# First attention's context products: 128x128 weights with zero blocks, or 64x64 tiles, in a five-stage transformer kernel

### What is the reference?

```python
qkv = jnp.einsum('bsh,hf->bsf', x, wqkv).reshape(b, s, 3, H, D)
q, k, v = (qkv[:, :, 0], qkv[:, :, 1], qkv[:, :, 2])
q = rope_alternate(q, pos)
k = rope_alternate(k, pos)
q = q / jnp.sqrt(jnp.float32(D)).astype(q.dtype)
logits = jnp.einsum('bqhd,bkhd->bhqk', q, k)
probs = jax.nn.softmax(logits + causal, axis=-1)
ctx = jnp.einsum('bhqk,bkhd->bqhd', probs, v).reshape(b, s, H * D)
return jnp.einsum('bsf,fh->bsh', ctx, wo)
```

### What was edited?

The value buffers lose their zero blocks: `vb` keeps for each head pair only 64 columns, with the first head's values in rows 0 to 63 and the second's in rows 64 to 127. Each product of `context` becomes two, one for each head h. Its weights are the 64x64 block in rows `half(h)`, its moving operand the same rows of `prT`, and it writes partitions `half(h)` of the same bank and columns as before. So one uses rows and columns 0 to 63 of the array, the other rows and columns 64 to 127. The two zeroings of `vb` are gone, and the two waits on `a_zero` count two less.

```diff
-        vb = [sb(f"v{k}", [P, 2, HEADS // 2, 2, HD0]) for k in range(2)]
+        vb = [sb(f"v{k}", [P, 2, HEADS // 2, HD0]) for k in range(2)]
...
-                sp.wait_ge(a_zero, 4)
+                sp.wait_ge(a_zero, 2)
...
                 pool.memset(kpad[:, :, :, :], 0.0).then_inc(a_zero, 1)
-                for t in vb:
-                    pool.memset(t[:, :, :, :, :], 0.0).then_inc(a_zero, 1)
                 pool.memset(xT[:, :, N:], 0.0).then_inc(a_zero, 1)
...
                     for j in range(4):
                         for s in range(2):
-                            mm = pe.matmul(banks[3 * g][:, j * P + S * s:j * P + S * s + S],
-                                           vb[p % 2][:, s, 4 * g + j, :, :], prT[:, 4 * g + j, half(s)],
-                                           start=True, stop=True)
+                            for h in range(2):
+                                mm = pe.matmul(banks[3 * g][half(h), j * P + S * s:j * P + S * s + S],
+                                               vb[p % 2][half(h), s, 4 * g + j, :], prT[half(h), 4 * g + j, half(s)],
+                                               start=True, stop=True)
                     mm.then_inc(a_c_ready, 1)
...
-                            last = act.activation(vb[i % 2][half(h), s, 4 * ch:4 * ch + 4, h, :], bank[half(s), :, h, :],
+                            last = act.activation(vb[i % 2][half(h), s, 4 * ch:4 * ch + 4, :], bank[half(s), :, h, :],
                                                   ACT.Copy)
...
-                        act.wait_ge(a_zero, 3)
+                        act.wait_ge(a_zero, 1)
```

### What did one profiled run look like?

How to read it: one execution, slowest core, us unless ns; L and a number is a source line. 1 busy time by engine, 2 the same in 40 slices (tenths; PEclk the granted TensorE clock), 3 DMA queues, 4 the chain that set the end, 5 groups by cost and what they waited for, 6 DMA issues and landing times. The chain is left out here.

```text
span 1591.9 us, 30625 instructions
## 1 busy us (share of the span) xinstructions
PE 1466.7 (92%) x10597; PEld 1302.3 (82%) x10597; DVE 921.2 (58%) x1796; ACT 673.0 (42%) x1393; POOL 644.0 (40%) x483
## 2 busy tenths in 40 slices
PE   5899999999699999999748999999998999899987
PEld 4799989998699999999647888888885788777776
DVE  5543444443688888433566777777775422366645
ACT  3365545654566665333223333333332211133364
POOL 3344554444777775000214555555545000122223
PEclk9999999998799999999659999999995999999989
DMA  6233443337444446000246555554326000021001
GB/s 225 68 114 112 146 147 130 104 132 258 173 159 160 160 159 227 1 1 1 109 146 205 134 134 132 134 133 92 71 35 187 0 1 1 18 71 31 2 7 47
DMA packets 105027, 165.87 MB, mean 104 GB/s; under 512 B 21017, under 2 KB 75266, under 8 KB 103726
## 3 DMA queue, kind: packets, MB, share of 16 engines
q1 hardware_dynamic: 91246, 145.00, 26.4%
q0 software_dynamic: 13632, 18.91, 7.0%
HBM read 120.52 MB, written 45.36 MB: 104 GB/s over the span
## 5 line engine op out<-in xcount | busy, mean ns | idle before, releaser
L940 DVE TENSOR_TENSOR hl<-hf,hh 128x256 fp32r<-128x256 f32 x152 | 127.1, 836 | 0.2
L746 PE MATMUL bank<-ring,x_hi 128*128 x284 | 120.3, 424 | 6.6 <-DVE x_lo L1528 6.6
L974 DVE TENSOR_TENSOR hf<-bank,ge 128x256 f32<-128x256 f32 x152 | 64.0, 421 | 103.2 <-ACT ge L916 101.5
L916 ACT ACTIVATE ge<-bank 128x256 f32<-128x256 f32 x152 | 58.2, 383 | 151.4 <-PE bank L748 151.3
L401 POOL TENSOR_TENSOR e_lo<-e_raw,e_hi 128x512 fp32r<-128x512 f32 x48 | 60.5, 1284 | 145.6 <-ACT e_hi L621 145.6
L748 PE MATMUL bank<-ring,x_lo 128*128 x284 | 113.0, 398 | 0.0
L747 PE MATMUL bank<-ring,x_hi 128*128 x284 | 112.8, 397 | 0.0
L1477 ACT ACTIVATE x_hi<-bank 128x256 fp32r<-128x256 f32 x71 | 27.2, 383 | 198.3 <-PE bank L1421 190.1
L379 POOL TENSOR_TENSOR qk<-rc,rs 128x512 f32<-128x512 f32 x64 | 81.1, 1278 | 68.1 <-DVE rs L686 66.8
L746 PE MATMUL bank<-xgh,w0h 128*128 128x256 f32 x304 | 87.7, 289 | 19.8 <-DVE xgl L987 12.4
L1337 POOL DMA_INDIRECT m_sums_even<-x_y,m_ids x36 | 62.4, 1734 | 79.8 <-DVE x_weight L1536 54.4
(11 more groups left out here) (395 smaller groups left out, 4608.2 us busy)
## 6 DMA issues: line engine op xcount, KB each, us to landing
ring<-m_split SPq DMA_DIRECT2D x8, 3072.0 KB, 10.9
m_split<-e_hi SPq DMA_DIRECT2D x48, 256.0 KB, 3.4
m_split<-e_lo SPq DMA_DIRECT2D x48, 256.0 KB, 3.7
w0s<-in_c_Wi SPq DMA_DIRECT2D x11, 1024.0 KB, 7.0
w1s<-in_c_Wi SPq DMA_DIRECT2D x11, 1024.0 KB, 6.7
w2s<-in_c_Wo SPq DMA_DIRECT2D x11, 1024.0 KB, 5.6
wsub<-in_c_wT SPq DMA_DIRECT2D x32, 256.0 KB, 3.1
e_raw<-in_m_guT SPq DMA_DIRECT2D x32, 256.0 KB, 4.3
```

Of the source, the lines that this page charges most:

```text
L746: pe.matmul(out, w[0], x[0], start=start, stop=False)
L916: act.activation(ge[f % 2][:, :], banks[f % 2][:, 0:SW], ACT.Gelu_apprx_tanh).then_inc(b_ge, 1)
L940: dve.tensor_tensor(hl[m % LAG][:, :], hf[m % 2][:, :], hh[m % LAG][:, :].bitcast(F32), ALU.subtract).then_inc(b_hl, 1)
L974: dve.tensor_tensor(hf[f % 2][:, :], banks[2 + f % 2][:, 0:SW], ge[f % 2][:, :], ALU.mult).then_inc(b_hf, 1)
```

### What were the times without the change?

| | |
|---|---|
| median of 3 runs | 1595.17 us (1594.68 to 1597.4) |
| profiled execution | 1593.95 us |
| its span, first to last instruction | 1591.9 us |
| mean granted TensorE clock | 0.951 |
| busy: PE, PEld | 1466.7 us (92%), 1302.3 us (82%) |
| busy: DVE, ACT, POOL | 921.2 us (58%), 673.0 us (42%), 644.0 us (40%) |
| records on TensorE | 10597 |

### Faster or slower?

The kernel now needs 1.5% less time.

The changed kernel takes 1570.91 us (median of 4 runs, 1569.44 to 1572.15), the kernel before 1595.29 (4 runs, 1594.68 to 1597.4): ratio 0.9846, 95% interval 0.9832 to 0.986. That is 24.4 us faster; forecast were 24.7. The profiled execution took 1570.6 us with a span of 1568.5.

A forecast was written before the change was run, and what follows sets the result against it. TensorE, busy 92% of the span and without a gap in the first stage's steps, was taken as the bound. Fifteen steps (21.8 us) and the drain (2.9) sum to 24.7 off 1595.17: 1570.5 us, range 1555 to 1578.

The forecast's parts named there:

- Two at once: Context products on two array places overlap in pairs: 2.05 us per step in place of 3.50, 1.45 saved; chance 0.78.
- The step that chose 28 ns: Spacing of the new context's records, taken from the adapter's hidden products, between 27.5 ns (loads) and 31 ns (products).
- The way in: Switch of the array from full size to half columns ahead of the context: 0.10 us per step.
- the way out: Switch of the array back to full size behind the context: 0.16 us per step.
- The sum: Fifteen steps at 1.45 us give 21.8, the drain 2.9: 24.7 us off the median of 1595.17.
- The drain: Sixteenth context, at the first stage's end, at half clock: about 4.1 us in place of 7.0, 2.9 off; last expert pieces move along.
- The cover: Other engines follow: 0.9 us to spare for the next input's low half, 2.26 for GpSimd's normalising; zeroings cost nothing.
- The serial rival: The two blocks share a PSUM bank and don't overlap: 54.7 ns per record, about 1599.6 us; chance 0.10.
- The rival of four at once: Every halved dimension halves the cost by itself: 13.7 ns per record, context 1.14 us, about 1555.1 us; chance 0.08.
- the router's 27 ns: Spacing of 16 tiny router products with 8 columns each, held against records at 13.7 ns.

The follow-up runs named there:

- e1: Changed kernel with each group's eight products of the first head before those of the second, so neighbours use the same array place: 1594.29 us, ratio 0.9992 to the kernel before.
- e4: Changed kernel with the second group writing the other head's partitions and groups interleaved, so context products use four 64x64 places in turn: 1560.62 us.
- e2: Changed kernel with zero blocks and zeroing put back, each product taking all 128 rows and 64 weight columns: 1571.53 us.
- e3: Changed kernel with the two groups interleaved so every second pair of neighbouring products writes two banks, still two diagonal places: 1572.76 us.
- e6: Changed kernel, plus the samples' own linear layer's 128x128 weights cut into two column halves used in turn: 1563.04 us.
- e5: Changed kernel with both e4's four places and e6's halved linear layer weights: 1557.22 us.
- e7: Kernel of e5 with the next input's high half put ahead of the last two of eight value copies on ScalarE: 1559.74 us.

### Why was the prediction right?

**Two at once.** Right, and for the stated reason: e1 takes the alternation away and with it all of the gain, e4 adds two places and doubles the rate. The step that chose 28 ns, from the adapter's rows, was 1.6 ns too low (29.6). It leaned to the loads' 27.5 and away from the products' 31. The way in was as read, 0.10 us; the way out is 2.01 - 64 x 0.0296 = 0.12 where 0.16 stood. So the context with its way in is 2.11 us and not 2.05, the mask products behind it take 0.02 more, and the step gained 1.37 us, not 1.45.

**The sum.** Fifteen steps gave 15 x 1.37 = 20.6 us where 21.8 stood, the drain 3.9 where 2.9 stood. The drain is from the start of the second last out projection to the barrier: 403.2 - 380.04 = 23.2 us before (that projection starts at 380.04 there), 378.6 - 359.34 = 19.3 after. Start and rest aside, that is 24.5 against 24.7. So the total is nearer than its terms, and that is luck: two errors of about one microsecond cancel.

**The drain.** It gained more because the last context did not run at half clock to its end, as the prediction had it: the granted clock was 0.50 (1.2 GHz) from 366 to 369 us and 0.86 on average from 369 to 370, on its way to 1.00, with TensorE at work since 365.53. From its start to the last copy of it are 3.08 us (367.16 to 370.24), where there were 7.13 (387.73 to 394.86). The last out projection, at 1.00 (2.4 GHz), gained another 2.3 us (3.84 in place of 6.11), but that did not reach the barrier. The barrier comes 8.34 us after the start of the last context copy in the kernel before and 8.36 in the changed one, behind the stores of the last expert pieces, and as much in e1 (8.3), where the out projection took 5.83 us. So the prediction was right that these pieces move with the copies; it did not say that they, and not the out projection, end the stage. What let the clock rise was not tested: in e2, e3 and e6 the last out projection takes 3.84 us too, in e4, e5 and e7 from 5.67 to 6.22.

**The cover.** Right: 0.9 us to spare for the low half of the input was forecast and 0.91 is there (211.00 to 211.91); GpSimd's 2.26 us stayed (201.30 to 203.56). The zeroings cost nothing, as said (e2 has them).

**The serial rival.** Its price was too high: e1, where neighbours share a place, stands at 1594.29 and no slower than the kernel before, where 1599.6 stood, since records in one place follow at 50.5 ns and not 54.7. Its condition was wrong: two row halves overlap in one bank (the changed kernel), and two banks for half of the neighbours make no difference (e3). The Trainium skill, TensorEngine Tiling (Array Packing), Restrictions and Gotchas, says that different row tiles cannot access one PSUM bank at the same time. The trace does not agree for tiles that write different partitions: 29.6 ns per record in one bank.

**The rival of four at once.** Rightly given little, by a reason that failed. The prediction held the router's 27 ns against it, as if no stream could be denser; e4 runs at 15 ns. The router's products are bf16 and leave one record each (16 for 16), those of the context two, so the two spacings do not compare. What speaks against the rival is that the change uses two places, and that halved rows by themselves give nothing (e2). The Trainium skill, TensorE: Matmul & The Clock Gate, "Wait — 56ns, not 53.3ns?", gives about 25 ns as the least distance between matmul starts; e4's records are closer, but each float32 product leaves two, so its products are 30 ns apart, and counted in products the trace does not contradict the page.

### What carries over to other kernels?

Where a product has few moving columns, so that records follow at the pace of the weight load (109 ns for 128 columns, at 64 moving columns as at 128), cut its weights into half-width blocks and let neighbouring products use different places of the array: here it went from 109 ns per record to 29.6 ns for twice as many, and the cut without the alternation gave nothing. All of this was measured on float32 products, most of it at the full clock. Zeros need not be there for it, and the rows need not be split for two places; for four places they must, and row halves that share partitions went to two banks (one bank was not tried for them). Before counting the gain, look for the next wait in the queue of the engine that prepares the following step: from 20.1 us per step on, ScalarE's copies were the bound, and another order of them only moved the wait.

### What was not expected?

- Half-width blocks in one place cost nearly what full-width blocks with zeros cost: a step of 22.28 us against 22.31.
- Records at 15 ns in e4, 64 in a row, below the 27 ns that the prediction took for dense.
- In the drain of the changed kernel the granted clock was 0.66 from 365 to 370 us and 1.00 from 370 to 375, with nearly the same idle time ahead of it (2.36 us, before 2.38) after which it had stayed at 0.50 up to 395. What makes the difference is open. It was worth nothing to the end of the stage once the last context was copied.
